# Rows fetched through an inverse table, results spread block by block, and a plan that serves the longest-ready step

## The edit

**Fetch instead of scatter.** `rows_in` now holds rows in token order, 2048 of them for each of four groups (a row for each of a token's two experts). SyncE stores HROW there in two plain transfers (`h_store`), before the places are known. `r_place` gives for each row its block (`rblock`, `rwhich`) and its place in the block (`rplace`). `r_hot` makes 0/1 matrices of 128x512 from the places (four a group, on VectorE) and `r_inv` multiplies them with `rwhich` (16 matmuls a group): the product holds, for each place of each block, the number of the row that belongs there, plus one, and 0 where the place stays empty. `r_ids` makes two integer tables of it: `of`, the rows to fetch, and `to`, the rows of `rows_out` to write; an empty place fetches row 2047 and writes to a spare row of its own. `r_tables` works out `woff` and `eoff`. The zero fills and `x_load` go; GpSimd fetches each block with one indirect DMA (`fetch`, 92 in all).

**Spread instead of gather.** Each block's results are written with one indirect DMA (`spread`, 92 in all) to their token's row, and after the group's last spread SyncE loads rows in token order with two plain transfers for 512 tokens (`o_load`). `o_store` and `gather` go.

**The planner.** A part now hands in a wish for a step with all the slots that it takes. Whenever an engine is free, the wish that has been ready longest goes (`serve`), with a head start or a handicap in us (`RANKS`). Buffers are taken at that moment. `enter` and `leave` replace `hold`: up to two blocks of silu or three head groups of exp in one turn (`QUOTA`) while another table is asked for. Some lengths change; the decay chain (`decayed`) begins at 20 instead of 45 us of the plan.

**Memory.** The value tile of attention (`vaug`) has rows 16 instead of 32 wide per head, small tables move into GO, one Fourier table lies in the fourth set of the last layer (free for sequences after `c_evac`), and OROW and GO begin with one buffer each and get the second when a table and the decay chain no longer need it.

```diff
+QUOTA = {"silu": 2, "exp": 3}
+PATIENCE = 1.0
+RANKS = {"route": -3.0, "route1": 4.0, "combine": -3.0, "quads": 0.0, "settle": 2.0, "attention": -6.0, "experts": 0.0, "layer": 0.0}
...
+    def serve(self, engine):
+
+        if self.free[engine] > self.now:
+            return False
+        ready = [w for w in self.wishes[engine] if self.found(w)]
+        if not ready:
+            return False
+        one = min(ready, key=lambda w: (w.at + w.rank, w.number))
...
+    def may(self, table):
+        others = any(t != table for t in self.asking)
+        full = self.entered >= QUOTA.get(self.inside, 0)
+        if table == self.inside:
+            return not (others and full)
+        return not self.within and (full or self.inside not in self.asking and self.now >= self.left_at + PATIENCE)
...
-        yield 45.0
+        yield 20.0
         for do in ("d_sig", "d_gamma", "d_ln", "d_exp", "d_in", "d_act"):
...
-            for j in range(2):
-                to = 8 * j + 4 * st.j + st.t
-                gp.indirect_dma_start(v.hs[k % 2], bass.IndirectOffsetOnAxis(ap=v.idx[k % 2][:, to:to + 1], axis=0),
-                                      cut(v.hrow[st.xt.i], st.t), None).then_inc(s[f"scat{k % 2}"], 16)
+        elif st.do == "fetch":
+
+            w.wait_ge(s["r_ids"], st.src.at)
+            for i in range(2):
+                w.wait_ge(s[f"h_store{i}"], stored(2 * k + i))
+            w.wait_ge(s[st.to.by], st.to.at)
+            gp.indirect_dma_start(cut(v.xrow[st.to.i], u % 4), None, v.hs[k],
+                                  bass.IndirectOffsetOnAxis(ap=v.of[k % 2][:, u:u + 1], axis=0)).then_inc(
+                                      s[f"fetch{n % 2}"], 16)
+        elif st.do == "spread":
+
+            w.wait_ge(s["r_tables"], k + 1)
+            w.wait_ge(s["o_rows"], st.src.at)
+            gp.indirect_dma_start(v.outs[k], bass.IndirectOffsetOnAxis(ap=v.to[k % 2][:, u:u + 1], axis=0),
+                                  cut(v.orow[st.xt.i], u % 4), None).then_inc(s[f"spread{n % 2}"], 16)
...
+        elif st.do == "r_hot":
+
+            w.wait_ge(s["r_place"], st.src.at)
+            w.wait_ge(s[st.to.by], st.to.at)
+            ve.tensor_tensor(v.xn[st.to.i][:, :].rearrange("p (c r) -> p c r", c=4),
+                             v.rplace[:, 4 * j:4 * j + 4].unsqueeze(2).broadcast_to([128, 4, 128]),
+                             v.below.unsqueeze(1).broadcast_to([128, 4, 128]), ALU.is_equal).then_inc(s["r_hot"], 1)
...
+        elif st.do == "r_inv":
+            w.wait_ge(s["r_hot"], st.src.at)
+            w.wait_ge(s[st.bank.by], st.bank.at)
+            for i in range(4):
+                x = pe.matmul(bk[:, 0:BLOCKS], cut(v.xn[st.xt.i], i), v.rwhich[:, 4 * j + i, :],
+                              start=(j == i == 0), stop=(j == i == 3))
```

More of the change, by code:

```diff
@@ L22 @@
 QUADS = 6
-ROWS = 128 * BLOCKS
 EPS_LN = 1e-5
@@ L110, with quad_size, moved, stored @@
     src2: "Step" = None
+def quad_size(i):
+    return min(4, BLOCKS - 4 * i)
+def moved(n):
+    return sum(16 * quad_size(m % QUADS) for m in range(n % 2, n + 1, 2))
+def stored(k):
+    return 32 * (k // 2 + 1)
 class Waits:
@@ L128, in __init__ @@
     def __init__(self, plan, numbers):
[L129 to L137, removed]
+        self.plan, self.left = plan, [Slot(i) for i in numbers]
     def give(self, slot, step, by=None, at=None):
         self.left.append(Slot(slot.i, by or step.do, at or step.at, step.done))
-        self.plan.wake(self)
+        self.plan.later(step.done, None)
+@dataclass
+class Wish:
+    do: str
+    rank: int
+    number: int
+    part: object
+    take: dict
+    at: float = 0.0
 class Plan:
     def __init__(self):
-        self.steps, self.count, self.now = [], {}, 0.0
+        self.steps, self.count, self.now, self.rank = [], {}, 0.0, 0
         self.free = {engine: 0.0 for engine in LENGTHS}
-        self.table, self.holder, self.holders, self.wanted = None, None, 0, []
+        self.wishes = {engine: [] for engine in LENGTHS}
+        self.table, self.inside, self.entered, self.within, self.asking, self.left_at = None, None, 0, 0, [], 0.0
         self.live, self.number, self.waiting, self.marks = [], 0, {}, {}
@@ L191, in run @@
             self.live.remove(one)
[L192 to L200, removed]
-        assert not self.waiting, list(self.waiting)
+            self.now = one[0]
+            if one[2]:
+                self.go_on(one[2], one[3], None)
@@ new lines, in serve @@
+    def serve(self, engine):
[5 more added lines that the diff above has]
+        one = min(ready, key=lambda w: (w.at + w.rank, w.number))
+        self.wishes[engine].remove(one)
+        slots = {}
+        for name, ring in one.take.items():
+            slots[name] = self.slot(ring)
+            ring.left.remove(slots[name])
+        self.go_on(one.part, one.rank, slots)
+        return True
@@ new lines, in found, with slot, add @@
+    def found(self, wish):
+        rings = list(wish.take.values())
+        return all(sum(s.done <= self.now for s in ring.left) >= rings.count(ring) for ring in rings)
+    def slot(self, ring):
+        return min((s for s in ring.left if s.done <= self.now), key=lambda s: s.done, default=None)
+    def add(self, do, take={}, **what):
+        engine, length = LENGTH[do]
+        self.number += 1
+        slots = yield Wish(do, 0, self.number, None, take)
+        at = self.count[do] = self.count.get(do, 0) + 1
+        if do in TABLES and TABLES[do] != self.table:
+            self.table = TABLES[do]
+            length += CHANGE
+        self.free[engine] = self.now + length
+        self.later(self.free[engine], None)
+        self.steps.append(Step(do, at, self.now + length + LANDING.get(do, HOP), **slots, **what))
+        return self.steps[-1]
@@ L203, in mark, with leave, call @@
+    def leave(self):
+        self.within -= 1
+        if not self.within:
+            self.left_at = self.now
+            self.wake("table")
+            self.begin(self.call())
+    def call(self):
+        yield self.now + PATIENCE
+        self.wake("table")
     def mark(self, what, step):
@@ L205, in mark, with marked @@
         self.wake(what)
-    def until(self, what):
+    def marked(self, what):
         while what not in self.marks:
             yield what
-        yield self.marks[what].done
         return self.marks[what]
[L213 to L231, removed]
+    def until(self, what):
+        yield from self.marked(what)
+        if self.marks[what].done > self.now:
+            yield self.marks[what].done
+        return self.marks[what]
     def turned_norm(self, c, after):
-        own = yield from self.norm.take()
-        st = self.add("n_stats", q=c, own=own, src=after)
+        st = yield from self.add("n_stats", {"own": self.norm}, q=c, src=after)
+        own = st.own
@@ L436, in block @@
+        self.aTs.give(st.xt, st)
         self.mark(("down", g, b), st)
```

908 lines of the change are left out of this document (455 added, 453 removed).

## What the kernel has to compute

```python
x = x + 0.5 * moe(layernorm(x));  x = x + attention(layernorm(x));  x = x + 0.5 * moe(layernorm(x))
x = x + 0.5 * rwkv(layernorm(x)); x = x + toeplitz(layernorm(x));   x = x + 0.5 * rwkv(layernorm(x))
# moe: h = rmsnorm(s @ W_in.T); logits = h @ Wr.T; the two best of 8 experts, softmax of their two logits
#      oe = rmsnorm((silu(h @ Wg[e].T) * (h @ Wu[e].T)) @ Wd[e].T); out = sum of gate * oe; rmsnorm(out) @ W_out.T
# attention: 16 heads of 8; softmax(q k' / sqrt 8) v, w_o        (within a sequence)
# rwkv: shift by a token, sigmoid gate, squared relu             (within a sequence)
# toeplitz: silu(x @ W_uv), a long convolution by Fourier transforms of length 512, gate, W_o
```

## Where the time went without the edit

| what | value |
|---|---|
| three runs | 746.36, 747.97 and 749.36 us, median 747.97 |
| profiled execution | 743.43 us, of which the span from first to last instruction is 741.7 us |
| mean granted TensorE clock | 0.93 |
| TensorE busy | 593.5 us, 80% of the span |
| VectorE, ScalarE, GpSimd busy | 435.8, 354.6 and 257.2 us |
| blocks | 92 (23 in each of 4 groups) |
| indirect DMAs | 64 scatters and 64 gathers |

### One profiled run, no edit

One profiled execution on the slowest core, in us unless ns is written; L12 is line 12 of the kernel. 1 busy time (PEld: TensorE's weight loads), 2 busy tenths in 40 slices (PEclk: granted clock), 3 DMA queues, 4 the chain that ended last, 5 costly groups with the idle time before them and its releaser, 6 DMA issues. The chain is left out here.

```text
span 741.7 us, 11933 instructions
## 1 busy us (share of the span) xinstructions
PE 593.5 (80%) x3939; PEld 469.1 (63%) x3939; DVE 435.8 (59%) x1232; ACT 354.6 (48%) x897; POOL 257.2 (35%) x353
## 2 busy tenths in 40 slices
PE   3621799999999879988987889997698999904795
PEld 2610688789886455555654566987587999803684
DVE  2771754345747765786767584563237868514665
ACT  2413445455555545556655457543345744603424
POOL 2527236027411731111206500113656333055241
PEclk9999999999999969999979899998889999955798
DMA  9811112113100100000001200022231000110000
GB/s 303 279 38 50 57 58 68 52 54 116 31 15 26 43 15 1 1 1 0 1 1 37 64 15 29 12 69 78 77 92 51 15 29 2 44 45 23 1 1 29
DMA packets 42011, 35.71 MB, mean 48 GB/s; under 512 B 4800, under 2 KB 36704, under 8 KB 41952
## 3 DMA queue, kind: packets, MB, share of 16 engines
q1 hardware_dynamic: 36992, 26.37, 11.2%
q0 software_dynamic: 4096, 8.40, 3.9%
q10 hardware_dynamic: 864, 0.18, 0.1%
HBM read 20.64 MB, written 14.29 MB: 47 GB/s over the span
## 5 line engine op out<-in xcount | busy, mean ns | idle before, releaser
L1451 DVE TENSOR_TENSOR SGA<-bank,SGA 128x512 f32<-128x512 f32 x92 | 62.6, 686 | 71.0 <-PE bank L1685 52.7
L1696 PE MATMUL bank<-WD,AT 128*128 x736 | 96.8, 277 | 5.5 <-ACT AT L1184 5.5
L1696 PEld LDWEIGHTS bank<-WD,AT 128*128 128x128 f32 x736 | 90.5, 191 | 11.3 <-issue 8.7
L1495 DVE TENSOR_REDUCE BIG<-bank 128x2 f32<-128x512 f32 x128 | 82.1, 682 | 24.2 <-PE bank L1723 23.9
L1229 ACT ACTIVATE BIG<-bank 128x512 f32<-128x512 f32 x128 | 69.1, 601 | 37.0 <-PE bank L1738 36.5
L1073 POOL DMA_INDIRECT rows_in<-HROW,idx x64 | 62.5, 977 | 58.6 <-DVE eoff L1437 41.0
L1180 ACT ACTIVATE SGA<-bank 128x512 f32<-128x512 f32 x92 | 55.2, 600 | 55.4 <-PE bank L1680 53.6
L1089 POOL DMA_INDIRECT GO<-rows_out,idx x64 | 61.4, 960 | 41.6 <-issue 37.6
L1184 ACT ACTIVATE AT<-bank 128x512 f32<-128x512 f32 x69 | 40.4, 597 | 43.9 <-PE bank L1612 41.0
L1034 POOL TENSOR_SCALAR scratch<-scratch 128x4 f32<-128x4 f32 (+1 forms) x40 | 8.3, 208 | 149.1 <-ACT OROW L1141 127.8
L1612 PE MATMUL bank<-ident,SGA 128*128 128x128 f32 x368 | 54.7, 276 | 1.2 <-DVE SGA L1451 1.2
(11 more groups left out here) (213 smaller groups left out, 1299.7 us busy)
## 6 DMA issues: line engine op xcount, KB each, us to landing
XROW<-rows_in SPq DMA_DIRECT2D x20, 256.0 KB, 2.9
rows_out<-OROW SPq DMA_DIRECT2D x20, 256.0 KB, 2.3
BIG<-in_w_e_dram SPq DMA_DIRECT2D x7, 512.0 KB, 8.0
rows_in<-OROW SPq DMA_DIRECT2D x2, 1472.0 KB, 13.9
WD<-in_w_e_dram SPq DMA_DIRECT2D x1, 2048.0 KB, 15.5
X<-in_x_dram SPq DMA_DIRECT2D x4, 256.0 KB, 7.3
rows_in<-HROW,idx POOLq DMA_INDIRECT x64, 2.2
GO<-rows_out,idx POOLq DMA_INDIRECT x64, 2.5
```

The source lines that it names most:

```text
L1451: ve.tensor_tensor(a, bk[:, :], a, ALU.mult).then_inc(s["gated"], 1)
L1495: ve.tensor_reduce(v.nm[st.to.i][:, :, 32 * j + 24], bk[:, :].rearrange("p (q k) -> p q k", q=2), AX.X, ALU.max, negate=True).then_inc(s[" ...
L1696: x = pe.matmul(cut(bk, u % 4), cut(v.aT[st.xt.i], f), cut(mine, f), start=(f == 0), stop=(f == 3))
```

## A guess before measuring

It took TensorE to bound the blocks in the middle and row moving both ends. A 741.7 us span, less 14, 4, 12 and 48, plus 14, gave 677.7; with 6.3 above the span, 684 us, range 645 to 740.

## Timing with the edit

The edit saved 6.1% of the run time.

The changed kernel takes 702.16 us (median of 4 runs, 698.75 to 710.29) where the kernel before takes 747.16 (4 runs): a ratio of 0.939 (95% interval 0.931 to 0.948). The forecast was 684 us, with 645 to 740 around it and 660 to 708 for its own case. It gains 45 us where 64 were forecast. The size came out; most of the reasons didn't, as the experiments show.

A forecast was written before the change was run, and what follows sets the result against it.

The forecast's parts named there:

- its own case: The prediction's own forecast among its rivals: 684 us, range 660 to 708, chance 53%.
- The start: Before the first blocks: a shorter route to the first row turn, -14 us, and no zero fills, -4 us.
- the new chain: At the start, from group 0's table work to the first row turn: compares, matmuls, row numbers, fetches; 12.3 us replacing 26.4.
- The tail: After the last result rows: three spreads and loads replace the gathers, so the last mixes come earlier; -12 us, bounds -6 and -15.
- The middle: From 81.4 to 540 us: the new order fills TensorE's idle time and half of attention's overlap; -48 us, bounds 0 and -78.
- The handovers' 23.0 us: TensorE's idle time from 400 to 540 us, around the scatters of groups 2 and 3, all claimed to go with them.
- The 28 us of overlap: Attention time counted as TensorE busy but claimed to be overlaps of modelled ends and gaps that could hold work; half taken.
- The inverse table: 16 added inverse-table matmuls a group on TensorE, group 0's in the idle start, three groups paid: +14 us, bounds 0 and +19.
- Table loads: Rival: each of 22 silu/exp table changes costs TensorE about 2.6 us and the middle's gain is lost; 790 us, chance 8%.
- GpSimd: Rival: VectorE's steps hold up descriptor writing, deciding above 1.22 us per indirect DMA; 810 us, chance 3%.
- More room: Rival: TensorE's whole middle idle and overlap is filled, as weight loads fill half of attention; 654 us, chance 17%.
- The markers: Six signs named in advance: first gate matmul, second mix, blocks between attention steps, TensorE idle, table loads, indirect DMA times.

The follow-up runs named there:

- old_rows: The new planner's order of steps over the old kernel's way of moving rows, its engine programs and buffers: 681.37 us, 0.915 of the kernel before.
- late_light: Changed kernel with most inverse work of groups 2 and 3 left out (they take row numbers of groups 0 and 1): 674.78 us, 0.906 of the kernel before.
- old_order: The new row path (inverse table, fetches, spreads) under the old planner, over the new engine programs: 760.82 us, 1.022 of the kernel before.
- no_ranks: Changed kernel with all the planner's ranks at zero, so each engine takes what has been ready longest: 719.07 us, 0.965 of the kernel before.
- inverse_first: Changed kernel with compares, inverse matmuls and row numbers of groups 2 and 3 ranked ahead of attention (-12): 682.67 us, 0.919 of the kernel before.
- slow_pool: Changed kernel with two spare tile fills on GpSimd before each fetch and spread, about 0.35 us more each: 732.13 us, 0.983 of the kernel before.
- split_place: Changed kernel with the 4.9 us of table work cut into two steps of about 2.4 us: 699.62 us, 0.936 of the kernel before.
- split_and_first: Changed kernel with the table work in two steps and the inverse work of groups 2 and 3 at rank -12: 701.83 us, 0.940 of the kernel before.
- dense_filler: Changed kernel with 14 discarded matmuls of 128x512 added in the last seven head pairs of attention: 707.16 us, 0.951 of the kernel before.

## Looking back

### Why the prediction was right in size and wrong in its reasons

**The start** (-14 and -4). The zero fill was sized right: the third norm begins at 17.6 us instead of 22.7 (21.9 in old_rows, which keeps the fills). The step "the new chain is 12.3 us" is off: from the table work's end (47.1) to the first row turn (66.5) it is 19.4, because compares counted "one behind the other" stand among row scaling, gating and weight splits on VectorE (47.5 to 53.6), the last matmuls behind a constant's (54.1), and fetches took up to 1.4 us each. The first gate matmul came 11 us earlier, where 18 were expected. And none of this reached attention: the exponentials' table comes at 219.38 us with the new rows and at 218.75 with the old. Group 0's first mix even comes later with the new rows (182.4 us against 176.4); what holds it isn't shown. No term of the sum asked what the head start hands on to.

**The tail** (-12). Right in size against the old rows in the same order (last scaled rows to second mix 21 us; old_rows 34), but only 5 us against the kernel before (26), and wrong in its parts: seven spreads were left and not three, and the sequences' products stand between them on GpSimd, so 13.4 us of spreading (605.1 to 618.6) in place of 3.5.

**The middle** (-48) failed as a mechanism. "Blocks are there to fill" attention: none did. "The handovers' 23.0 us sit around the scatters, all of it" goes: old_rows keeps every scatter and has 0.2 us of gaps in that stage, so the gaps were the order's, not the scatters'. The 28 us of overlap, half of which the sum wanted to fill, rest on one burst of eight weight matmuls in 0.75 us; the next four in the same trace took as long:

```profile
247.93 0.73 PE L1738 MATMUL bank<-qk 64*128 64x256 f32 x4
```

So that much room was never shown, and with no block there it wasn't tried. That the order's 60 us came near 48 + 12 of the forecast is coincidence.

**The inverse table** (+14, bounds 0 and +19) was too small, with one mechanism left out. "Group 0's fall into the idle start" doesn't hold, as doubling shows (first gate matmul 5 us later): the four groups' matmuls are busy for 21.8 us, not 14, and in sum they are paid. And where the change puts it, the inverse work of the late groups costs 27 us (late_light), 24 of them in attention's last quarter (75 us against 51): with a wait of 2.8 us, compares strung out over 33 us, and TensorE at half clock beside them. The sum priced a count of instructions; no term had a clock in it, although show 0.91 in just this stage.

**The rivals.** Table loads: 7 and not 22, so that rival never had its condition. Where attention and blocks did mix, more loads stand in the trace: 17 in old_order (761 us), 13 in no_ranks (719), 9 in inverse_first (683). The Trainium skill (Perfetto Trace Analysis, Optimization Strategy) says that interleaving regimes with different limits may help; no run here parts such a gain from the rest of its order, and the one with the most mixing is the slowest. GpSimd: fetches and spreads last 0.956 and 0.982 us in the median against 0.959 and 0.946, the longest 1.54 against 1.21, so most of them aren't held up longer than before and the rival lacked its condition. Its price was not too high, though: 0.34 us more for each gives 23 x 0.7 = 16 us by its sum (8 x 1.61 + 1.2 against 13.4), and 30 were measured (slow_pool). More room, by the weight loads' share: it is 57% of the attention stage after (127.6 of 222) and 54% before (122.4 of 227), and 58% in old_rows; no stretch came near the blocks' share, so the rule of the Trainium skill that the prediction cites (Perfetto Trace Analysis, Identifying the Most-Contended Engine) wasn't put to the test as a limit; its sum of 652 was 50 us under the result.

**The markers.** These are the signs that the prediction named in advance. Two of six held: indirect DMAs under 1.0 us at the median (0.956 and 0.982), and TensorE idle under 25 us in the middle (23.1 from 70.3 to 603 us, by the windows), though not for the reason given. First gate matmul near 63 us (70.3), 11 us to the second mix (21), blocks between attention steps, and 22 table loads didn't. The text named "attention and blocks run one after the other again" as a sign of being wrong; they do.

What stays open: why the clock stays at half for 55 us in some of these orders and for 10 to 40 in others. In the changed kernel, old_rows and inverse_first it falls right behind group 2's table work (381, 386 and 381 us); neither the wait (split_place) nor the spacing of the compares (split_and_first) decides alone how long. dense_filler shows that more matmul work in the stretch brings it back; what it is about that work isn't shown.

### What to carry to other kernels

Change the order and the data path apart before you credit either: here the part that looked like the gain cost 20 us and the planner hid it; old_rows (0.915) and inverse_first (0.919) beat both the kernel before and the change. A head start or an earlier end counts only as far as the next stage waits for it, so follow each saved microsecond to its reader. And price a new step on a busy engine by where it stands in the queue and by the granted clock of that window, not by count times duration.

### What the runs showed of the hardware

TensorE can stand at the lower of its two levels while it is busy nearly all the time: 0.50 over 35 us with 34.5 busy. It had idled for 1.6 of 2 us just before it fell. Matmuls of 64x256 then take 0.45 to 0.47 us each by the records where they take 0.31 to 0.32 from 340 to 370 us. At the very start a shown clock of 1.00 says little: in old_rows eight 128x8 matmuls take 1.72 us at 31.4 us, at a shown 1.00, and in the changed kernel the same eight take 0.96 at 25.9 us, also at 1.00, after which 0.52 is shown (32 to 40 us).
